# Starting a scan from unscaled weights beside dummy products, and picking experts by quarters on two engines

**Profile.** One profiled execution on the slowest core, in us unless ns is written; L12 is line 12 of the kernel. 1 busy time (PEld: TensorE's weight loads), 2 busy tenths in 40 slices (PEclk: granted clock), 3 DMA queues, 4 the chain that ended last, 5 costly groups with the idle time before them and its releaser, 6 DMA issues.

```text
span 340.4 us, 4444 instructions
## 1 busy us (share of the span) xinstructions
PE 236.2 (69%) x1465; PEld 172.8 (51%) x1465; DVE 245.2 (72%) x413; ACT 122.5 (36%) x224; POOL 102.0 (30%) x147
## 2 busy tenths in 40 slices
PE   1288964682395989940978969635649765999993
PEld 1276862451242889830856759524538762332321
DVE  5996849877766000069999743599999599999993
ACT  3343342254223556531445525731324132231110
POOL 4415470587000880000056650001662403030000
PEclk9999995858589699985899989969995555699999
DMA  7100000000000000000000000000005870297611
GB/s 244 28 2 1 2 1 0 2 1 0 0 0 1 2 0 2 0 3 0 0 2 0 2 0 2 1 0 0 2 1 131 202 164 0 55 210 194 160 64 62
DMA packets 6635, 13.08 MB, mean 38 GB/s; under 512 B 2774, under 2 KB 3030, under 8 KB 6614
## 3 DMA queue, kind: packets, MB, share of 16 engines
q1 hardware_dynamic: 6470, 12.81, 14.8%
q10 hardware_dynamic: 144, 0.01, 0.0%
HBM read 2.32 MB, written 2.10 MB: 13 GB/s over the span
## 4 chain that ended last, share of the span: by engine, by line
PE 42%; DVE 41%; issue 6%; POOL 4%; ACT 4%; DMA 1%; SPq 0%; DVEq 0%; POOLq 0%; ACTq 0%
DVE var L318 5%; DVE sums L310 5%; PE ps L1166 4%; PE ps L823 4%; PE ps L1146 4%; PE ps L819 4%; PE ps L525 3%; DVE xn L514 3%; PE ps L1062 2%; DVE xn L1610 2%; PE ps L1076 2%; PE ps L997 2%; DVE gated L1598 2%; PE ps L1158 2%; PE ps L923 2%
## 5 line engine op out<-in xcount | busy, mean ns | idle before, releaser
L525 PE MATMUL ps<-ident,xn 128*128 128x128 f32 x176 | 36.5, 349 | 60.6 <-DVE xn L514 28.3
L525 PEld LDWEIGHTS ps<-ident,xn 128*128 128x128 f32 x176 | 26.2, 181 | 74.4 <-issue 41.5
L704 POOL TENSOR_TENSOR gated<-gated,mask_c x16 | 21.0, 1333 | 54.0 <-DVE gated L1598 54.0
L721 POOL TENSOR_TENSOR x<-x,sg 128x512 f32 x16 | 21.2, 1331 | 42.0 <-DVE sg L1628 40.5
L318 DVE TENSOR_REDUCE var<-squares 128x32 f32<-128x1024 f32 (+1 forms) x24 | 26.9, 1120 | 0.0
L1146 PE MATMUL ps<-gated,pick 96*128 96x512 bf16 x64 | 21.7, 427 | 2.6 <-ACT gated L1372 1.2
L534 ACT ACTIVATE xt<-ps 128x512 f32<-128x512 f32 (+1 forms) x24 | 12.4, 525 | 30.2 <-PE ps L525 30.1
L856 ACT ACTIVATE gated_t<-ps,bn 128x128 f32<-128x128 f32 x56 | 18.0, 366 | 13.1 <-PE ps L823 11.2
L310 DVE TENSOR_REDUCE sums<-x 128x32 f32<-128x1024 f32 x16 | 19.4, 1212 | 3.4 <-DMA x<-in_x_dram 2.0
L314 ACT ACTIVATE squares<-x 128x1024 f32<-128x1024 f32 x16 | 16.8, 1054 | 13.6 <-DVE x L1583 6.3
L823 PE MATMUL ps<-gated_t,v_t 128*128 (+1 forms) x104 | 19.1, 308 | 0.5 <-ACT gated_t L856 0.5
(11 more groups left out here) (245 smaller groups left out, 548.5 us busy)
## 6 DMA issues: line engine op xcount, KB each, us to landing
out_gate<-gated SPq DMA_DIRECT2D x32, 128.0 KB, 2.3
x_copies<-gated SPq DMA_DIRECT2D x32, 128.0 KB, 2.4
x<-in_x_dram SPq DMA_DIRECT2D x4, 512.0 KB, 5.8
out_dram<-x SPq DMA_DIRECT2D x8, 256.0 KB, 2.2
e_full<-in_L_ffn_expert_b_dram SPq DMA_DIRECT2D x12, 1.0 KB
mask_a<-in_L_conv_mask_dram SPq DMA_DIRECT2D x1, 64.0 KB, 7.1
mask_c<-in_L_conv_mask_dram SPq DMA_DIRECT2D x1, 64.0 KB, 1.8
w_x<-in_L_ffn_expert_w_dram SPq DMA_DIRECT2D x1, 32.0 KB
```

What stands on the lines that cost most here:

```text
L525: ins = pe.transpose(bank(s)[:, t * P:(t + 1) * P], xn[:, s, t, :], ident[:, :])
L704: pool.tensor_tensor(v, v, m.to_broadcast([P, chans, n]), ALU.mult).then_inc(pj.masked, 1)
L721: pool.tensor_tensor(v, v, sg[:, s, :], ALU.add).then_inc(pj.added, 1)
```

**Old kernel.**

- median of three runs: 341.1 us
- profiled execution: 342.12 us, span 340.4 us
- mean granted TensorE clock: 0.848 of full speed
- busy share: PE 69%, VectorE 72%, ScalarE 36%, POOL 30%
- chain that ended last: PE 42%, VectorE 41%, issue 6%, POOL 4%, ScalarE 4%

**Computes.**

```python
def _L0_ffn_ref(x, W, V, gamma, beta):
    Wx = jnp.einsum('bti,hi->bth', x, W)
    flat = Wx.reshape(B * T, H)
    mean = jnp.mean(flat, axis=0)
    var = jnp.var(flat, axis=0)
    Wx = ((flat - mean) * jax.lax.rsqrt(var + BN_EPS) * gamma + beta).reshape(B, T, H)
    def step(yt, wx_t):
        yt = jax.nn.sigmoid(wx_t + yt @ V.T)
        return (yt, yt)
    _, ys = jax.lax.scan(step, y0, jnp.swapaxes(Wx, 0, 1))

def _L1_ffn_ref(x, router_w, router_b, expert_w, expert_b):
    router_probs = jax.nn.softmax(x @ router_w + router_b, axis=-1)
    top_p, top_i = jax.lax.top_k(router_probs, 2)
    top_p = top_p / jnp.sum(top_p, axis=-1, keepdims=True)
    expert_out = jnp.einsum('bnd,edc->bnec', x, expert_w) + expert_b
    gathered = jnp.take_along_axis(expert_out, top_i[..., None], axis=2)
    return jnp.einsum('bnk,bnkc->bnc', top_p, gathered)
```

**Patch.** In the scan, the first product of each stream uses the unscaled weights, and the sigmoid applies the scale. The square root moves from ScalarE to VectorE as bit arithmetic with Newton steps. TensorE makes 3, 2 and 6 dummy products between the averages. The second sweep starts from the last states themselves, with its input products ahead of the wait, and no longer from copies.

In the expert stage, the logits of each quarter lie in a bank of their own. VectorE picks for two quarters in 14 operations each. For the other two, POOL does all but the four reductions, which VectorE makes between the weighings. The weights of the two picks are sigmoids of plus and minus the difference of the logits, where an exponential and a reciprocal stood. The spread weights have three pairs of banks for two, and the sums one bank for two. Cut to its core:

```diff
-            if first:
-                for st in range(2):
-                    pe.matmul(summed(st, FIRST, FIRST % 2), w_bs[:, :], x_cm[:, CHUNK * st + FIRST, :],
-                              start=True, stop=True, skip_group_check=True).then_inc(stepped[st], 1)
...
+            if not first:
+                last = y_cm[:, 2 * CHUNK - 1, :]
                 for st in range(2):
+                    pe.matmul(summed(st, 0, 0), w_bs[:, :], x_cm[:, CHUNK * st, :], start=True, stop=False,
+                              skip_group_check=True)
+                if begun:
+                    begun()
+                pe.matmul(summed(0, 0, 0), v_next[:, :], last, start=False, stop=False, skip_group_check=True)
...
+            def idle_products(n):
+                for _ in range(n):
+                    pe.matmul(bank(1).rearrange("p (k o) -> p k o", o=P), ones_h[:, :],
+                              ones_b[:, :].unsqueeze(1).to_broadcast([P, GROUP, P]), start=True, stop=True,
+                              skip_group_check=True)
+            pe.wait_ge(p_b.used, GROUPS - 1)
+            for st in range(2):
+                pe.matmul(bank(2 + 2 * st)[:, 0:P], w_bt[:, :], x_cm[:, CHUNK * st + FIRST, :], start=True,
+                          stop=True, skip_group_check=True).then_inc(s_step[st], 1)
+            idle_products(3)
             pe.wait_ge(bn_dve, 1)
...
+            idle_products(2)
             pe.wait_ge(bn_dve, 2)
...
+            idle_products(6)
             pe.wait_ge(bn_dve, 3)
...
-            pe.wait_ge(ends_kept, 1)
-            sweep_pe(pe, s_step, s_state, SWEPT)
+            sweep_pe(pe, s_step, s_state, SWEPT, begun=first_swept)
...
-            act.wait_ge(bn_var, 1)
-            act.activation(bn[:, 4:5], bn[:, 3:4], ACT.Sqrt).then_inc(bn_act, 1)
             act.wait_ge(bn_done, 1)
-            sweep_act(act, s_step, s_state, -FIRST, FIRST)
-            act.wait_ge(ends_kept, 1)
-            sweep_act(act, s_step, s_state, SWEPT)
+            for st in range(2):
+                act.wait_ge(s_step[st], 1)
+                act.activation(y_cm[:, CHUNK * st + FIRST, :], bank(2 + 2 * st)[:, 0:P], ACT.Sigmoid,
+                               bias=bn[:, 9:10], scale=bn[:, 8:9]).then_inc(s_state[st], 1)
+            sweep_act(act, s_step, s_state, -FIRST, FIRST + 1)
+            sweep_act(act, s_step, s_state, SWEPT, kept=lambda: act.wait_ge(ends_kept, 1))
...
+            root_of(dve, bn[:, 3:4], bn[:, 4:5], bn[:, 5:6])
...
+            def drop_first(q):
+                pool.wait_ge(most_found, found_at(q, 1))
+                then(pool, pool.tensor_tensor(of(eq, q), of(eq, q), each(1, q), ALU.subtract))
+                pool.tensor_scalar(of(sel1, q), of(eq, q), 0.0, None, ALU.is_equal)
+                then(pool, pool.tensor_scalar(of(sel2, q), of(eq, q), 0.0, LOWEST, ALU.is_equal, ALU.mult))
+                pool.tensor_tensor(of(lg, q), of(lg, q), of(sel2, q), ALU.add).then_inc(pool_ranked, 1)
...
+            leave(0)
+            pick_first(2)
+            leave(1)
+            drop_first(2)
+            pick_first(3)
+            pick_second(2)
+            add_second(2)
+            leave(2)
+            drop_first(3)
+            pick_second(3)
+            add_second(3)
+            leave(3)
...
-            router(GROUPS - 1)
-            turn_weights(0)
             pe.wait_ge(x_mid_kept, 1)
+            turn_weights(0)
+            router(GROUPS - 1)
...
+                act.activation(quarter(red[:, 4, :], q), quarter(red[:, 2, :], q), ACT.Sigmoid)
+                act.activation(quarter(red[:, 5, :], q), quarter(red[:, 2, :], q), ACT.Sigmoid,
+                               scale=-1.0).then_inc(d_second, 1)
...
+            find_most(0, 2)
+            find_most(0, 3)
+            finds = dict(zip((1, 5, 7, 9, 14, 17), FOUND[2:]))
             for G in range(GROUPS):
                 for s in range(S):
                     weigh(4 * G + s)
-                    if G < 2:
-                        choose(1, 8 + 4 * G + s)
+                    if 4 * G + s in finds:
+                        find_most(*finds[4 * G + s])
```

More of the change, by code:

```diff
@@ L51 @@
 EPS_C = 1e-6
-STEPS = 16
+STEPS = 14
+PICKED = 2
+LOGIT_BANKS = (2, 3, 6, 7)
+FOUND = ((0, 2), (0, 3), (1, 2), (2, 2), (3, 2), (1, 3), (2, 3), (3, 3))
+RANKED = ((0, 2), (1, 2), (0, 3), (2, 2), (1, 3), (2, 3))
 K3 = 3 * S * EXPERTS
+PAIRS = (0, 4, 6)
 LOWEST = -3.0e38
@@ L260, in build @@
         chosen = sem("chosen")
-        d_exp = sem("d_exp")
+        d_second = sem("d_second")
+        logits_kept = sem("logits_kept")
+        pool_ranked = sem("pool_ranked")
+        most_found = sem("most_found")
+        pool_chosen = sem("pool_chosen")
         y_again = sem("y_again")
@@ L342, in take_rstd @@
             chain(dve, dve.scalar_tensor_tensor(t, t, -0.5 * CUBIC ** 3, v, ALU.mult, ALU.mult))
+        def take_rstd(dve, nm, p):
+            v, y, t = piece(nm, sd, p), piece(nm, rstd, p), piece(nm, newton, p)
+            root_of(dve, v, y, t)
             dve.scalar_tensor_tensor(y, t, 1.5 * CUBIC, y, ALU.add, ALU.mult).then_inc(nm.done, 1)
@@ L641, in cast_at, with found_at @@
         def cast_at(q, k):
-            return 4 * (q // 2) + 2 * k + q % 2 + 1
+            return 2 * q + k + 1
+        def found_at(q, n):
+            return FOUND.index((n, q)) + 1
         @block.gpsimd
@@ L798, in leave_second, with leave, of, each @@
                                    ALU.subtract).then_inc(w_left, 1)
[L800 to L804, removed]
+            def leave(q):
+                leave_first(q)
+                leave_second(q)
+            def of(t, q):
+                return quarter(t, q)
+            def each(m, q):
+                return bcast(quarter(red[:, m, :], q), EXPERTS)
@@ new lines, in _, with ranked, pick_first @@
+            ranks = rank[:, :].unsqueeze(1).to_broadcast([P, QT, EXPERTS])
+            def ranked(dst, t, m, q):
+                then(pool, pool.tensor_tensor(of(t, q), of(t, q), each(m, q), ALU.subtract))
+                then(pool, pool.tensor_scalar(of(dst, q), of(t, q), 0.0, None, ALU.is_equal))
+                pool.tensor_tensor(of(dst, q), of(dst, q), ranks, ALU.mult).then_inc(pool_ranked, 1)
+            def pick_first(q):
+                pool.wait_ge(most_found, found_at(q, 0))
+                ranked(eq, lg, 0, q)
@@ new lines, in drop_first, with pick_second @@
+            def drop_first(q):
[4 more added lines that the diff above has]
+                pool.tensor_tensor(of(lg, q), of(lg, q), of(sel2, q), ALU.add).then_inc(pool_ranked, 1)
+            def pick_second(q):
+                pool.wait_ge(most_found, found_at(q, 2))
+                then(pool, pool.tensor_tensor(of(pr, q), of(lg, q), each(2, q), ALU.subtract))
+                then(pool, pool.tensor_scalar(of(eq, q), of(pr, q), 0.0, None, ALU.is_equal))
+                pool.tensor_tensor(of(eq, q), of(eq, q), ranks, ALU.mult).then_inc(pool_ranked, 1)
+                pool.wait_ge(d_second, q + 1)
+                then(pool, pool.tensor_tensor(of(sel1, q), of(sel1, q), each(5, q), ALU.mult))
@@ new lines, in add_second @@
+            def add_second(q):
+                pool.wait_ge(most_found, found_at(q, 3))
+                then(pool, pool.tensor_tensor(of(eq, q), of(eq, q), each(3, q), ALU.subtract))
+                then(pool, pool.tensor_scalar(of(sel2, q), of(eq, q), 0.0, None, ALU.is_equal))
+                then(pool, pool.tensor_tensor(of(sel2, q), of(sel2, q), each(4, q), ALU.mult))
+                pool.tensor_tensor(of(wgt, q), of(sel1, q), of(sel2, q), ALU.add).then_inc(pool_chosen, 1)
+            leave(0)
@@ L807, in flat, with sweep_pe @@
+            pick_first(2)
[9 more added lines that the diff above has]
+            leave(3)
         def flat(t, J):
             return t[:, bass.ds(J, 1), :].rearrange("p a i -> p (a i)") if not isinstance(J, int) else t[:, J, :]
-        def sweep_pe(pe, stepped, state, base, first=False):
+        def sweep_pe(pe, stepped, state, base, first=False, begun=None):
@@ L849, in sweep_pe, with sweep_act @@
                     step(body * it + begin + 3 + k, (begin + 3 + k) % 2)
-        def sweep_act(act, stepped, state, base, first=0):
+        def sweep_act(act, stepped, state, base, first=0, kept=None):
             for k in range(first, CHUNK):
+                if kept and k == CHUNK - 1:
+                    kept()
                 for st in range(2):
@@ L1110, in _, with bias_r @@
             pe.wait_ge(p_z.used, GROUPS)
-            for b in range(2):
-                bias_into(bank(2 + b), "R")
+            def bias_r(q):
+                lo, hi = RAW["R"]
+                pe.matmul(bank(LOGIT_BANKS[q])[:, 0:QT * EXPERTS].rearrange("p (k o) -> p k o", o=EXPERTS),
+                          ones_h[:, :], rows[:, lo:hi].unsqueeze(1).to_broadcast([P, QT, EXPERTS]), start=True,
+                          stop=False, skip_group_check=True)
+            for q in range(QUARTERS):
```

(115 more changed lines are left out.)

66 lines of the change are left out of this document (28 added, 38 removed).

**Predicted.** Waits for TensorE and ScalarE were taken to bound the scan, VectorE's picking and then weighing the expert stage. 341.1 less 4.2 (scan) less 5.4 (experts: 6 gained, 0.6 lost) gave 331.5 us, range 327.5 to 335.5.

**Outcome.** Faster: a run takes 2.7% less time than it did.

The changed kernel takes 331.99 us (median of 4 runs, 330.64 to 332.79) beside 340.99 us for the kernel before (4 runs, 340.33 to 341.93). The ratio is 0.973, with a 95% interval of 0.969 to 0.977: 9.0 us faster.

The account below looks back on a forecast made before the run.

Parts of the forecast that it names:

- the scan's 4.2 us: Scan: total gain forecast, from an earlier start (1.5 us), TensorE's clock held (1.7) and the hand-over between sweeps (1.0).
- the term for the expert loop: Expert loop: VectorE sheds 3 us of work, but TensorE's low clock and POOL's chains hold it up; 0.6 us lost.
- the gain credited to the earlier first weighing: Expert stage: quarters let picking start sooner, so the first weighing comes near 280.4 us and not 286.40, 6 us gained.
- the table reload: Scan start: ScalarE's table reload after the square root delays the first state to 112.91 us, though the bias is ready at 110.08.
- The clock: Scan's first three steps: dummy products hold TensorE's granted clock, at 0.50 before, and save about 1.7 us.
- the earlier start: Scan start: no square root on ScalarE and unscaled first products; second step still needs scaled weights at about 111.2; 1.5 us gained.
- Hand-over: Between the scan's sweeps: ScalarE's idle 1.78 us falls by 1.0 us without the copies on the path.
- Slower side: Expert stage: six reductions each wait some 2 us for POOL, third and fourth quarter's weights late; 343 us, slower given 0.02.

**Why the prediction was right, and which of its steps were not.**

The measured 332.0 us lie 0.5 us from the 331.5 that were forecast, and the forecast had the two stages right in size: by the traces the scan gave 4.2 us, as forecast, and the experts 6.1, where 5.4 were forecast. (With the scan's part alone the kernel took 3.6 us less, 2.5 to 4.9 by the interval.) That the sums agree so closely is in part luck. Two of the reasons were wrong, the scan's 4.2 us came as 1.0, 2.3 and 0.9 where 1.5, 1.7 and 1.0 were forecast, and the term for the expert loop was a difference of two errors.

**Main cause, experts.** From POOL's scaling of the fifth group to the last weighing VectorE paces the kernel. Before, this took 68.87 us, of which VectorE was busy 61.92 and not busy 6.95. After, it takes 62.76 us: busy 57.12, not busy 5.64. So 6.1 us came from 4.8 us less work on VectorE and 1.3 us less waiting. When POOL's share of the picking was put back on VectorE, with all four quarters still picked as quarters and the last one not late, VectorE was busy for 64.81 us and the stretch took 68.35. That kernel took 0.9892 of the time before, and the kernel before with only the scan's part of the change took 0.9893. So 5.6 of the 6.1 us hang on POOL: it took 7.7 us of work off VectorE, for 2.1 us more waiting. The rest of the expert part made 2.9 us more work for VectorE and 3.4 us less waiting, which leaves 0.5 us.

**Failed step: the gain credited to the earlier first weighing.** The prediction said that quarters bring the first weighing 6 us earlier, that this is the gain, and that the loop loses a little. The first weighing came 6.4 us earlier and the loop lost 0.3, so the numbers hold. The reason does not: picking by quarters with no help from POOL brought it 6.9 us earlier and gained next to nothing, because the picks that were put off came back in the loop, and each costs 0.42 us for half the tokens of one that cost 0.69. What quarters do is end VectorE's wait of 3.88 us ahead of its first pick; that pays for their dearer operations, and the rest is POOL's. The moment of the first weighing was also set by something else than forecast. The prediction had fourteen picks end after 5.6 us and the weights wait for TensorE's last group. The first fourteen took 7.8 us, and VectorE, busy for 14.12 of the 15.01 us, went from its last operation ahead of the loop into the first weighing without a wait that the trace shows.

**Loop, a difference of two errors.** The prediction had the loop lose 0.6 us, from 3 us less work and so some 3.6 us more waits; it lost 0.3, from 2.1 us less work and 2.4 us more not busy. The prediction had VectorE shed eight picks of 0.69 us in the loop for six reductions of 0.4. Two of those picks worked on 64 values only (0.19 and 0.55 us), so it was 2.1 us of busy time (45.10 to 42.99), not 3. It expected POOL to hold VectorE up, and POOL did, for 1.2 us, though POOL's comparisons took 0.85 to 1.07 us where 0.65 was taken for every operation. What it did not have is the single bank for sums and turned weights: TensorE waited 1.2 us for ScalarE three times, and VectorE's waits for TensorE rose from 2.2 to 3.1 us. With POOL's 1.2 us this ate the shed work.

**Failed step: the table reload.** The prediction held the reload behind ScalarE's square root responsible for the late first state, and counted on the root's removal. With the root put back on ScalarE and the rest of the change kept, the reload ran again, 1.28 us long, yet the first state came 4.04 us after the start of the statistics' aggregate, against 4.58 in the changed kernel and 6.84 before. The load had been on the path only because the wait for the first product stood ahead of it, and that product needed the scaled weights: ScalarE stood idle for 3.10 us until TensorE had made it, and then loaded for 1.28 us. Products from unscaled weights free it. Moving the root to VectorE costs 0.5 us by the traces, as the prediction guessed for its eight operations, and gains nothing beside the early product (331.3 us with the root on ScalarE, 332.0 in the changed kernel, no difference clear of the noise). Taking the load away without the early product, so with the first products from the scaled weights again, is nearly as good (5.80 us; the first sweep ends 0.6 us later). Either part would have done; the change has both. The Trainium skill, in "ScalarE: Activation LUTs", section "What ACT_TABLE_LOAD costs", gives 1283 ns for a load, and the traces agree with 1.28 us; it adds about 1380 ns of drain to every switch. The measurement differs: with the root on ScalarE beside the early product, the load started 0.02 us behind the root's end, and in the kernel before the sigmoid started 0.02 us behind the load's end, so no such drain stood on either side of a load.

**The clock, undersized.** The dummy products were said to hold TensorE's clock for 1.7 us of gain. The step held: with them the granted clock was 1.00 from the aggregate to the end of the first sweep, without them 0.82 over the same work, with 0.64 in the 6.5 us from 112.5 us on, and the sweep ended 2.3 us later (19.35 against 17.05 us). So of the 3.3 us gained up to the end of the first sweep 2.3 hang on the dummies, and only 1.0 was there without them, where the prediction had 1.5 for the earlier start. These shares hold in this order only: no run kept the late first state beside the dummies.

**Hand-over.** Starting the second sweep from the last states, not from copies, was priced at 1.0 us; it gave 0.9 (1.68 to 0.77 us).

**Slower side.** The feared case, VectorE waiting 2 us for POOL at each of six reductions and late weights, did not come: two waits of 0.9 and 0.3 us. It was not far off for the weights, though. With all picks on VectorE and the last quarter's done only by 312 us, VectorE waited 6.8 us for TensorE in the profiled execution and the kernel took 341.4 us (median; four executions of ten took 336.9 to 338.2).

**What to carry to other kernels.**

Where one engine paces a stage from its first operation to its last, count its work and its waits over the whole stage; an earlier first result is no gain if the work that was put off comes back on the same engine. If a table load sits between two waits, look at which of the waits stands ahead of it: making that one come early hid the load here, and no arithmetic had to be moved off ScalarE. And when a chain of small operations on another engine leaves TensorE idle ahead of a latency-bound loop, dummy products in that pause are worth testing by the granted clock of the loop's first steps.

**What the runs showed of the hardware that was not expected.**

VectorE's and POOL's operations stretched each other when VectorE's had both inputs in SBUF. Picking operations of the same size in the changed kernel, the first three while POOL scales a group, the last without POOL:

```profile
262.06 0.42 DVE L1776 TENSOR_TENSOR gated_t<-ps,red 128x256 f32<-128x256 f32 x1
...
263.59 0.70 DVE L1782 TENSOR_TENSOR gated_t<-gated_t,red 128x256 f32<-128x256 f32 x1
...
264.32 1.15 DVE L1784 SCALAR_TENSOR_TENSOR gated_t<-gated_t 128x256 f32<-128x256 f32 x1
...
266.52 1.23 POOL L525 TENSOR_TENSOR xn<-x,rstd 128x512 f32<-128x512 f32 x1 [1.33 <-PE ps L536]
...
272.12 0.43 DVE L1784 SCALAR_TENSOR_TENSOR gated_t<-gated_t 128x256 f32<-128x256 f32 x1
```

The operation with one input in PSUM (L1776) kept its 0.42 us; those with both inputs in SBUF took 0.70 and 1.15 us, where the second took 0.43 later, and POOL's own scaling took 1.23 us where it took 1.05 before. The weighings in the loop, one input in PSUM, took 1.21 to 1.23 us with POOL busy beside them and without. The Trainium skill says in "GPSIMD Engine Reference", section "1. Specifications", that POOL shares its SBUF interfaces with VectorE and contends with instructions that have two SBUF inputs. These rows agree. They also fit that POOL could take over the picking in the loop at little cost: what it ran beside was mostly weighings. No run tried it beside other operations.

TensorE's granted clock was 0.50, the lower of its two levels, all through the router products (261.77 to 276.78 us), with TensorE busy for 13.90 of the 15.01 us.
